# Masking one key tile in four on VectorE behind the exponential, in place of a mask matmul on TensorE

### Which function is being tuned?

```python
def _attn(q, k, v, mask):
    scale = 1.0 / np.sqrt(HD)
    s = jnp.einsum('bqhd,bkhd->bhqk', q, k) * scale
    s = jnp.where(mask, s, jnp.finfo(s.dtype).min)
    a = jax.nn.softmax(s, axis=-1)
    return jnp.einsum('bhqk,bkhd->bqhd', a, v)
...
self_out = _attn(q, k, v, attn_mask[None, None]).reshape(b, s, d) @ attn_out_W
x = x + g_msa * self_out
```

### Which lines change?

For key tile 1 (`CUT`) of the four the mask matmul in layer 1 is left out. The exponential is taken of the unmasked scores, and VectorE then takes the minimum of `probs` with a table, in place: 0 where the key is masked, 1e30 where it isn't. The table is the old mask tile, rewritten once in the preparation. VectorE does this in `cut`, one step after the scores of that head, behind that step's row maximum. The values products of that tile wait for the new semaphore `b_cut` in place of `b_exp`, and their first half is issued one step later (steps 2 and 3 of a group of four, in place of 1 and 3). Two semaphores of the preparation are merged into one (`silu_turn`).

```diff
@@ scores_of (TensorE)
                 ins = mm(PS[:, EXP_BANK["b_exp", u], :], KSs[n % 2][:, j, P * kt:P * kt + P], QZs[n % 2][i][:, j, :],
-                         stop=l != 1)
-                if l == 1:
+                         stop=l != 1 or kt == CUT)
+                if l == 1 and kt != CUT:
                     ins = mm(PS[:, EXP_BANK["b_exp", u], :], identb[:, :], MBT[:, kt, :], start=False)
                 ins.then_inc(S["b_ready"], 1)
@@ values_of (TensorE)
-                pe.wait_ge(S["b_exp"], 4 * u + 4)
+                if kt == CUT and n < B:
+                    pe.wait_ge(S["b_cut"], 16 * n + grp - CUT + 4)
+                else:
+                    pe.wait_ge(S["b_exp"], 4 * u + 4)
@@ main_step (TensorE)
-                if item(s)[0] and p % 4 in (1, 3) and p >= 5:
-                    values_of(s, p // 4 - 1, p % 4 // 2)
+                if item(s)[0] and p >= 5:
+                    late = s < B and (p // 4 - 1) % 4 == CUT
+                    if p % 4 in ((2, 3) if late else (1, 3)):
+                        values_of(s, p // 4 - 1, p % 4 // 3)
@@ self_mask_out (VectorE, preparation)
+                after(done[0])
+                after(step(v.tensor_scalar(MBT[:, CUT, :], MBT[:, CUT, :], MASKED / 2, -MASKED, ALU.is_ge, ALU.mult)))
@@ VectorE
+            def cut(n, p):
+
+                dve.wait_ge(S["b_exp"], 64 * n + p + 1)
+                probs = GP[:, 4 * (p // 4 % 2) + p % 4, :]
+                v.tensor_tensor(probs, probs, MBT[:, CUT, :], ALU.min).then_inc(S["b_cut"], 1)
@@ main_step (VectorE), after maximum_of(n, a)
+                if 0 <= s < B and (p - 1) // 4 % 4 == CUT:
+                    cut(s, p - 1)
@@
+CUT = 1
```

More of the change, by code:

```diff
@@ L241, in build @@
         names = """early_in bulk_in x_loaded key_rows_in const_rows_in base_consts prep_dve ada_ps ctx_norm
-            ctx_turn kv_ps kc_out vc_out prep_kparts kc0_in prep_stacked mask_stage
+            silu_turn kv_ps kc_out vc_out prep_kparts kc0_in prep_stacked mask_stage
             prep_mask_rows unrolled zf_st zf_ag zf_ve zf_rs zf_xn zf_xnT zf_h zf_yps zf_y
-            zf_yb zf_x zf_gate_ps zf_gate zf_up_ps zf_hid silu_ready  stored late_consts
-            late_rows b_ready b_exp b_pv b_u a_ready a_used a_minus a_m a_mTps a_mT rows_low rows_high f_qkps f_rope f_q f_k f_qpart
+            zf_yb zf_x zf_gate_ps zf_gate zf_up_ps zf_hid stored late_consts
+            late_rows b_ready b_exp b_cut b_pv b_u a_ready a_used a_minus a_m a_mTps a_mT rows_low rows_high f_qkps f_rope f_q f_k f_qpart
             f_kpart k_low k_high q_low q_high v_ps v_in x_in0 c1_T c1_rec c1_on c1_onT c1_oT c1_yps c1_y c1_yb c1_x
@@ L796, in _ @@
             act.wait_ge(S["early_in"], 16 * 5)
-            a_.activation(scond[:, :], COL[:, CT["cond"][0]:CT["cond"][0] + B], ACT.Silu).then_inc(S["silu_ready"], 1)
+            a_.activation(scond[:, :], COL[:, CT["cond"][0]:CT["cond"][0] + B], ACT.Silu).then_inc(S["silu_turn"], 1)
             def ctx_keys_out(l):
@@ L838, in layer0_step @@
                 if s == 0 and p == 0:
-                    act.wait_ge(S["ctx_turn"], 1)
-                    out_of(ctxLT[:, :], PS[:, PREP_ADA, 128:128 + B * NC], S["ctx_turn"])
+                    act.wait_ge(S["silu_turn"], 2)
+                    out_of(ctxLT[:, :], PS[:, PREP_ADA, 128:128 + B * NC], S["silu_turn"])
                     ctx_keys_out(0)
@@ L1064, in _ @@
             pe.wait_ge(S["early_in"], 16 * 5)
-            pe.wait_ge(S["silu_ready"], 1)
+            pe.wait_ge(S["silu_turn"], 1)
             modulation(range(FIRST_CHUNKS), M0).then_inc(S["ada_ps"], 1)
@@ L1081, in prepared_rest @@
                     ins = t_.transpose(PS[:, PREP_ADA, 128 + NC * b:128 + NC * b + NC], ctxK[:, b, :], ident[0:NC, 0:NC])
-                ins.then_inc(S["ctx_turn"], 1)
+                ins.then_inc(S["silu_turn"], 1)
             def ctx_products(l):
                 if l == 3:
-                    pe.wait_ge(S["ctx_turn"], 2)
+                    pe.wait_ge(S["silu_turn"], 3)
                     pe.wait_ge(S["kc_out"], 2)
```

### What did one profiled run look like?

One profiled execution on the slowest core, in us unless ns is written; L12 is line 12 of the kernel. 1 busy time (PEld: TensorE's weight loads), 2 busy tenths in 40 slices (PEclk: granted clock), 3 DMA queues, 4 the chain that ended last, 5 costly groups with the idle time before them and its releaser, 6 DMA issues.

```text
span 1690.4 us, 29399 instructions
## 1 busy us (share of the span) xinstructions
PE 1370.9 (81%) x10426; PEld 616.9 (36%) x10550; DVE 1119.1 (66%) x4007; ACT 923.6 (55%) x1711; POOL 483.0 (29%) x643
## 2 busy tenths in 40 slices
PE   3564756776747899999999999999999999998856
PEld 3443545453323333333333333333333333333322
DVE  2457787875668777867667676767777777773231
ACT  0114454544531456566666666666666666676733
POOL 3153334332260305140414141414141413201010
PEclk9665565558867999999999999999999999999966
DMA  6241213103022403020212121212111121201010
GB/s 221 40 73 26 37 22 39 22 2 50 1 66 64 103 7 58 14 48 6 45 21 40 25 41 25 41 25 40 26 37 29 32 34 27 40 9 25 8 31 7
DMA packets 63843, 63.52 MB, mean 38 GB/s; under 512 B 25699, under 2 KB 58083, under 8 KB 62456
## 3 DMA queue, kind: packets, MB, share of 16 engines
q1 hardware_dynamic: 49344, 43.28, 14.0%
q0 software_dynamic: 13248, 14.08, 4.3%
q10 hardware_dynamic: 1104, 4.26, 0.7%
HBM read 15.67 MB, written 1.05 MB: 10 GB/s over the span
## 4 chain that ended last, share of the span: by engine, by line
PE 46%; DVE 12%; issue 9%; ACT 6%; POOL 3%; DMA 1%; SPq 1%; POOLq 0%; DVEq 0%; ACTq 0%
PE PS L1053 42%; DVE minus_max L1767 4%; PE PS L1113 4%; ACT probs L820 1%; ACT hidden L827 1%; DVE out_normed L1747 1%; DMA room<-room 1%; DVE stats L1735 1%; DVE ctx_keys_stacked L1764 1%; DVE cross_minus_max L1942 1%; ACT out_channels L808 1%; DVE x_state L1753 1%; POOL rstd L623 1%; POOL room L731 1%; POOL room L734 1%
## 5 line engine op out<-in xcount | busy, mean ns | idle before, releaser
L820 ACT ACTIVATE probs<-PS 128x512 f32<-128x512 f32 x768 | 449.9, 595 | 300.2 <-PE PS L1053 238.3
L1767 DVE TENSOR_REDUCE minus_max<-PS 128x1 f32<-128x512 f32 x512 | 347.4, 687 | 185.4 <-PE PS L1053 183.0
L1053 PE MATMUL PS<-probs,values 128*32 128x256 f32 (+1 forms) x4096 | 276.0, 368 | 0.1
L623 POOL TENSOR_TENSOR rstd<-ve,minus_half 128x4 f32<-128x4 f32 x48 | 49.3, 1026 | 725.4 <-DVE ve L1742 725.4
L1764 DVE CUSTOM_DVE_ANT_0 ctx_keys_stacked<-PS,self_bias 128x512 bf16<-128x512 f32 x256 | 171.7, 688 | 91.3 <-PE PS L1053 75.9
L1053 PE MATMUL PS<-room 128*128 128x512 bf16 (+1 forms) x381 | 140.3, 382 | 8.1 <-DVE minus_max L1767 2.6
L827 ACT ACTIVATE hidden<-PS 77x512 f32<-77x512 f32 x192 | 111.7, 591 | 54.4 <-PE PS L1053 54.3
L1053 PEld LDWEIGHTS PS<-probs,values 128*32 128x32 f32 (+1 forms) x4096 | 87.6, 121 | 141.1 <-issue 84.7
L1053 PE MATMUL PS<-out_channels,weights 128*128 128x512 f32 x184 | 104.9, 683 | 17.6 <-ACT out_channels L808 9.7
L1942 DVE TENSOR_REDUCE cross_minus_max<-PS 128x4 f32<-128x308 f32 x192 | 89.5, 472 | 32.2 <-PE PS L1053 28.8
L1053 PE MATMUL PS<-k_stacked,q_stacked 48*64 48x64 bf16 (+1 forms) x700 | 86.3, 279 | 29.6 <-DVE minus_max L1850 14.8
(11 more groups left out here) (214 smaller groups left out, 2405.5 us busy)
## 6 DMA issues: line engine op xcount, KB each, us to landing
room<-room SPq DMA_DIRECT2D x96, 64.0 KB
room<-qk_parts SPq DMA_DIRECT2D x144, 32.0 KB
k_stacked<-qk_parts POOLq DMA_DIRECT2D x144, 32.0 KB, 3.2
room<-qk_parts POOLq DMA_DIRECT2D x144, 32.0 KB, 3.4
weights<-in_wpack ACTq DMA_DIRECT2D x1, 3200.0 KB
q_stacked<-qk_parts SPq DMA_DIRECT2D x48, 64.0 KB
k_stacked<-qk_parts SPq DMA_DIRECT2D x48, 64.0 KB
room<-out_rows SPq DMA_DIRECT2D x48, 64.0 KB
```

What stands on the lines that cost most here:

```text
L623: g.tensor_tensor(rstd_[:, :], ve_[:, :], mhalf[:, :], ALU.pow).then_inc(done, 1)
L820: a_.activation(GP[:, 4 * (grp % 2) + p % 4, :], PS[:, EXP_BANK["b_exp", u], :], ACT.Exp).then_inc(S["b_exp"], 1)
L1053: return t_.matmul(o, a, m, start=start, stop=stop, **kw)
L1767: v.tensor_reduce(mneg[:, t, 2 * j + i:2 * j + i + 1], PS[:, MAX_BANK["a_used", 64 * n + a], :], AX.X, ALU.max, negate=True).then_inc(S["a ...
```

### How fast was the old version?

| what | value |
| --- | --- |
| median of 3 runs | 1689.88 us (1686.31 to 1692.05) |
| the profiled execution | 1692.27 us, span 1690.4 us |
| TensorE busy | 1370.9 us (81%) |
| VectorE busy | 1119.1 us (66%) |
| ScalarE busy | 923.6 us (55%) |
| granted TensorE clock, mean | 0.877 |
| mask matmuls in the trace | first at 563.7 us, last at 902.9 us |
| chain of waits from 760 to 785 us | TensorE matmuls of L1053 90.3%, VectorE's masked maxima 2.8% |

### What was expected?

Layer 1 was taken as bounded by TensorE, busy 79.9 to 83.3 us of every 85. The terms -13.8 (mask matmuls) + 7 (minima's delays) + 0.5 (table) = -6.3 us gave 1683.6 us, range 1674 to 1694.

### Faster or slower?

Change in run time: +0.86%.

| | before | after |
| --- | --- | --- |
| median of 6 runs | 1690.97 us (1686.31 to 1695.65) | 1706.17 us (1700.48 to 1709.55) |
| the profiled execution | span 1690.4 us | span 1707.3 us |

The ratio is 1.0086 (95% interval 1.0068 to 1.0104): about 14.5 us slower, where 6.3 us faster was forecast.

What follows compares the result with a forecast made beforehand.

Steps and rivals of the forecast that it cites:

- a mask matmul costs 0.215 us: TensorE in layer 1: each mask matmul costs the path about 0.215 us by distance of starts, not its shown 0.38 us.
- 64 of them give 13.8 us: TensorE in layer 1: leaving out 64 of 256 mask matmuls saves 13.8 us, if TensorE can close up.
- a minimum takes 0.75 us: VectorE in layer 1: each minimum over 128x512 f32 takes 0.75 us, 48 us in all, against about 95 us idle.
- there is room for the first two rows of four minima in each slot: VectorE at steps 5 to 8 and 21 to 24 of each slot: room for the minima, no cost counted.
- the four terms that missed: Layer 1: mask gain 13.8 us, first two rows no cost, last two rows 7 us, later values products nothing.
- about 7 us were counted: Steps 37 to 40: about 0.3 us a slot; steps 53 to 56: about 2 us in three slots, less in slot 0.
- values products one step later cost nothing: Key tile 1 in layer 1: products start one step later, leaving two steps for the last minimum; nothing counted.
- -13.8 + 7 = -6.8 us: Layer 1: 13.8 us saved on mask matmuls, less 7 us given back at the third and last rows of minima.
- The 0.5 us counted for building the table: Ahead of layer 1: building the mask table adds about 0.5 us.
- The way to slower that was named: Layer 1: slow minima, six of sixteen quads stall TensorE 4.3 - 0.9 us each, ten save 0.86; +12 us, 1702 us; slower 0.18.
- The 1.08 us: VectorE beside GpSimd's work: a minimum takes 1.08 us or more, the length shown for subtractions of two SBUF operands.

### Why was the prediction wrong?

The main cause, outright: a minimum of VectorE costs TensorE more than the matmul it replaces saves, because VectorE is the engine that frees TensorE's banks. With only the 64 mask matmuls left out the kernel was 10.5 us faster (ratio 0.9938; 8.8 us of it seen in layer 1). With the 64 minima back at their steps, but with nothing waiting for them, it was 5.8 us slower than before. The minima's time on VectorE alone is thus worth about 16 us, 15.1 us of it seen in layer 1. The dependency of the values products and their later steps add another 8.7 us (5.1 us in layer 1), and the whole change is 14.5 us slower. Cut from 512 to 8 columns, with all waits and steps kept, the same minima left the kernel 4.2 us faster than before, so it is their length that counts.

Point by point (a slot is one sequence of layer 1 in 64 steps; a half slot is the stretch from its step 3 to its step 35 or from there to step 3 of the next, and holds eight minima):

- That a mask matmul costs 0.215 us and not the 0.38 us of its length was right as a price: two steps of slot 0 took 1.54 us without their masks and 1.97 us with them. The clock that went with it was full in three of the four windows read; the first shows 0.97.
- That 64 of them give 13.8 us was too much. The masks alone gave 8.8 us in layer 1: 1.2 to 1.5 us for eight masks in the first three half slots, 0.9 to 1.05 us in the later ones. With them gone TensorE's weight loads waited 26.3 us for VectorE's maxima in place of 16.2 us, so part of the gain turned into waits that the masks had filled. An engine that is 97% busy over a window of 85 us doesn't set the pace at each place in it.
- That a minimum takes 0.75 us was right: 713 ns in the mean, 687 in the median. The Trainium skill, page "VectorE: DVE Perf Modes", section "The TRN2 errata — SBUF-src ops pay a fixed extra latency per instruction", gives (N+151)/0.96 ns for an f32 tensor_tensor add of N columns, 691 ns for 512. An estimate from that formula for 8 columns is 166 ns. The runs agree closely, with medians of 687 and 162 ns for minima whose second operand is bf16.
- That there is room for the first two rows of four minima in each slot, and so no cost, is the step that failed, and in layer 1 it is the largest of the four terms that missed. It compared busy time with idle time over a stretch. But VectorE's work comes in steps, and a bank can't be refilled before its maximum is read. With a minimum behind each maximum VectorE needed 1.21 us a step, where the whole step had taken 0.985 us. VectorE's idle time before, 0.62 us in every second step, was too short for a minimum of 0.61 us in each. With the minima in place and nothing waiting for them, the four half slots that hold these two rows lost 1.0, 2.2, 1.35 and 1.4 us against the kernel without the masks, 5.9 us in all where nothing was counted. The half slots with the last two rows lost 1.3, 3.1, 2.6 and 2.2 us, 9.15 us where about 7 us were counted.
- That values products one step later cost nothing was wrong too. Moving them with nothing else changed made the kernel 4.4 us slower (ratio 1.0026), 2.7 us of it in layer 1; at the place looked at, the half that moved had filled a wait of TensorE for the cross exponentials. Together with the wait for the minima it was 8.7 us, 5.1 us in layer 1. Yet with the minima the later steps are the smaller evil: back at the old steps the kernel took 1715.68 us, ratio 1.013, since TensorE stood up to 2.8 us before a minimum, and the granted clock fell to half for 6.8 us twice.
- Together: for layer 1 and its gain the forecast had -13.8 + 7 = -6.8 us, and the traces had -8.8 + 5.9 + 9.15 + 5.1 = +11.3 us. The 18 us between them are 5.9 us for the first two rows, 5.1 us for the values products, 5.0 us of gain that didn't come, and 2.2 us for the last two rows. The 0.5 us counted for building the table can't be told from the other differences ahead of layer 1, which began 0.9 us later.
- The way to slower that was named, 12 us if the minima take 1.08 us and six of sixteen rows stall, came near in size by luck. Five of the 64 minima took 1.00 to 1.04 us, and the loss was spread over all eight half slots, 0.4 to 2.4 us each. The 1.08 us was itself a mean of two kinds: of the four subtractions two took 0.69 us and two, beside a tensor instruction of GpSimd, 1.47 and 1.49 us.

That four minima stand in a row is not the core. With one head of every group masked on VectorE, one minimum every fourth step, the kernel was still 4.1 us slower than before (ratio 1.0024). That kernel also had no later values products, so beside the one whose minima nothing waited for it won only 2.6 us in layer 1. Its light steps did run faster than before, 3.72 us for four against 3.94 us; the loss in layer 1 came from the second halves of the slots, 0.4, 3.7, 0.3 and 0.5 us against before, and in the one with 3.7 us an estimated 1.9 us are a lower clock. So the time per step explains the light stretches, and for the rest the runs show only that more work on VectorE there costs TensorE time. What stays open beside that is about 3 us of the 14.5 us that lie outside layer 1, in the preparation and in the clock at the end.

### What carries over to other kernels?

Before work is moved from the busiest engine to one with idle time, take the distance of two starts on both engines for one step: if the second engine's work per step with the new instruction is longer than the first engine's step, the idle share of the stretch tells nothing. That it is shorter is not enough either: with one minimum every fourth step it was, 3.1 against 3.7 us, and the kernel still lost 4.1 us, most of it in one half slot in which VectorE was busy for 42.05 of 48.40 us. An engine that frees the first one's buffers is on its path even at 72% busy, as VectorE was in layer 1. And test the gain alone, by leaving the work out: here that was 8.8 to 10.5 us where the price times the count said 13.8, and it bounded what any replacement could win.

### What did the runs show of the hardware?

Two VectorE instructions of 0.69 us shown length start 0.61 us apart when the second has nothing to wait for (589.38, 589.99, 590.60 us), so a row of them is 12% cheaper than the sum of their lengths. A minimum cut from 512 to 8 columns fell from 0.69 to 0.16 us, not to a sixty-fourth. A minimum that began while a tensor instruction of GpSimd ran took 1.00 to 1.04 us (five of 64 in the kernel after) and the others 0.70 us or less. With the values products at their old steps TensorE began no matmul between 760.22 and 763.38 us, and its granted clock went from full to half, 1.2 GHz, at 762.1 us and back at 768.9 us. In the kernel after TensorE's longest wait in the same place was 1.25 us, and the clock stayed at 1.00.
